# One kernel, a transformer with a recurrent layer: VectorE's side work in the first 16 steps placed anew

### What is the reference?

```python
def step(carry, x):
    h, stopped = carry
    stop = jnp.logical_or(stopped, jnp.mean(x) == 0)
    logits = jnp.concatenate([x, h]) @ W_attn.T + b_attn
    aw = jax.nn.softmax(logits)
    applied = aw @ enc
    comb = jax.nn.relu(jnp.concatenate([x, applied]) @ W_comb.T + b_comb)
    h_new = jnp.tanh(comb @ W_ih.T + b_ih + h @ W_hh.T + b_hh)
    out = h_new @ W_out.T + b_out
    out = jnp.where(stop, jnp.zeros_like(out), out)
    h = jnp.where(stop, h, h_new)
    return ((h, stop), out)
...
x = x + _L0_xcond_ref(_layernorm(x), cond_1024, ctx_1024, ...)          # the recurrence
x = x + _L0_ffn_ref(_layernorm(x), ...)                                 # 64 experts, 8 taken per row
x = x + _L1_xcond_ref(_layernorm(x), cond_1024[:, None, :], ctx_1024, ...)  # two attentions, gated FF
x = x + _L1_ffn_ref(_layernorm(x), ...)
```

### What does the change do?

The second low half of a pair of setup groups moves from place 1 to place 2. The check of one chunk's flags becomes one piece (scan, three additions, comparison) and is put in gaps 14, 39, 51 and 58. The output weights are split in gaps 35, 38, 39 and 42 instead of 27, 31, 35 and 37; the two left-over products `M` go ahead of the folded ones in each round of the order; the expert weights from the fourth piece to the ninth are split one step later.

```diff
@@ -441,7 +441,7 @@
         late_M = groups[n_folded:N_SETUP - 8]
         del groups[n_folded:]
         while late_M or folded:
-            for now in (folded[:2], late_M[:2]):
+            for now in (late_M[:2], folded[:2]):
                 if now:
                     paired.add(len(groups))
                     groups.extend(now)
@@ -480,14 +480,19 @@
 
             return slot + (slot % IDLE_GAPS == 3)
 
+        def low_gap(slot):
+
+            out = out_gap(slot)
+            return out + 1 if slot % IDLE_GAPS else out + 2
+
         def late_out(gap, low):
 
-            return [g for slot, g in LATE.items() if out_gap(slot) + low == gap and (splits(g) or not low)]
-
-
-        SPLITS = {4 * (c if c <= SHARED else c + 6) + 2: c for c in range(WEIGHTS)}
-
-        O_SPLIT = {27: 0, 31: 1, 35: 2, 37: 3}
+            return [g for slot, g in LATE.items() if (low_gap(slot) if low else out_gap(slot)) == gap and (splits(g) or not low)]
+
+
+        SPLITS = {4 * (c if c < 3 else c + 1 if c <= SHARED else c + 6) + 2: c for c in range(WEIGHTS)}
+
+        O_SPLIT = {35: 0, 38: 1, 39: 2, 42: 3}
 
         def o_raw(i):
             return raw_o[:, i // 2, 4 * (i % 2):4 * (i % 2) + 4, :]
@@ -510,9 +515,7 @@
 
 
         GAPS = IDLE_GAPS * SPC
-        STOPS = {9: ("scan", 0), 13: ("adds", 0), 15: ("flags", 0), 17: "sum0", 18: "count0", 21: "keep0",
-                 37: ("scan", 1), 41: ("adds", 1), 43: ("flags", 1), 45: ("scan", 2), 47: ("adds", 2), 49: ("flags", 2),
-                 53: ("scan", 3), 55: ("adds", 3), 57: ("flags", 3), 59: "sum", 61: "count", 62: "keep", GAPS + 9: "scales"}
+        STOPS = {14: 0, 15: "sum0", 16: "count0", 18: "keep0", 39: 1, 51: 2, 58: 3, 59: "sum", 61: "count", 62: "keep", GAPS + 9: "scales"}
 
         EARLY = {0: ("project",), 2: ("residual", "stats"), 6: ("x1T",), 10: ("xn2T",), 12: ("router",), 14: ("sig0",),
                  15: ("sig1", "sfc"), 16: ("halves",), 18: ("quarters", "pairs"), 20: ("top2",), 21: ("more",), 22: ("equal", "rank"),
@@ -1315,18 +1318,16 @@
 
             def stops(p):
 
-                b4 = scan.rearrange("p (n k x) -> p n k x", k=4, x=32)[:, :, :, 31]
-                if isinstance(p, tuple) and p[0] == "scan":
-                    dve.wait_ge(s["exact_ready"], (p[1] + 1) * 17)
+                if isinstance(p, int):
+                    dve.wait_ge(s["exact_ready"], (p + 1) * 17)
                     settle(V.tensor_tensor_scan(scan, blockmask[:, :],
-                                                cen[:, :, :].rearrange("p n d -> p (n d)")[:, p[1] * CT:(p[1] + 1) * CT],
+                                                cen[:, :, :].rearrange("p n d -> p (n d)")[:, p * CT:(p + 1) * CT],
                                                 0.0, mul, add))
-                elif isinstance(p, tuple) and p[0] == "adds":
+                    b4 = scan.rearrange("p (n k x) -> p n k x", k=4, x=32)[:, :, :, 31]
                     settle(V.tensor_tensor(bsum[:, 0, :], b4[:, :, 0], b4[:, :, 1], add))
                     settle(V.tensor_tensor(bsum[:, 1, :], bsum[:, 0, :], b4[:, :, 2], add))
                     settle(V.tensor_tensor(bsum[:, 0, :], bsum[:, 1, :], b4[:, :, 3], add))
-                elif isinstance(p, tuple):
-                    settle(V.tensor_scalar(flags[:, p[1] * TPC:(p[1] + 1) * TPC], bsum[:, 0, :], 0.0, None, ALU.is_equal))
+                    settle(V.tensor_scalar(flags[:, p * TPC:(p + 1) * TPC], bsum[:, 0, :], 0.0, None, ALU.is_equal))
                 elif p in ("sum0", "sum"):
                     c = slice(0, TPC if p == "sum0" else NT)
                     settle(V.tensor_tensor_scan(incl[:, c], blockmask[:, 1:1 + c.stop], flags[:, c], 0.0, mul, add))
```

### What does the profiler show before the change?

The page is one execution under the profiler, slowest core; times in us unless marked ns, Lnnn a source line. Parts: engine busy times, 40 slices in busy tenths (PEclk is TensorE's granted clock), DMA queues, the critical chain, the costliest instruction groups (busy, mean ns, idle before and its releaser), DMA issues. The chain is left out here.

```text
span 1024.3 us, 32088 instructions
## 1 busy us (share of the span) xinstructions
PE 908.9 (89%) x13472; PEld 717.0 (70%) x13472; DVE 739.2 (72%) x1834; ACT 479.2 (47%) x899; POOL 565.5 (55%) x516
## 2 busy tenths in 40 slices
PE   3478668999999999999998997999999999998886
PEld 3356556777878787778776875778777777777554
DVE  5666675776867677676769665877878778787665
ACT  2134322423232322323232225778787787877752
POOL 3588831334343433434354555767676876767673
PEclk9555555999999999999999998999999999999998
DMA  9212007342223232222233320000000000000001
GB/s 252 40 40 67 3 1 158 94 113 70 80 52 82 67 83 66 63 84 65 84 86 99 110 83 1 3 4 3 3 3 4 3 3 4 3 3 3 3 1 42
DMA packets 46532, 51.81 MB, mean 51 GB/s; under 512 B 22165, under 2 KB 37302, under 8 KB 46390
## 3 DMA queue, kind: packets, MB, share of 16 engines
q1 hardware_dynamic: 43472, 48.78, 18.4%
q10 hardware_dynamic: 2918, 1.01, 0.6%
HBM read 48.20 MB, written 1.57 MB: 49 GB/s over the span
## 5 line engine op out<-in xcount | busy, mean ns | idle before, releaser
L760 POOL TENSOR_TENSOR ex<-ex,xn 128x512 f32<-128x512 f32 x128 | 163.8, 1280 | 247.5 <-ACT thcb L1013 160.4
L1013 ACT ACTIVATE thcb<-ps 128x512 f32<-128x512 f32 x132 | 78.9, 598 | 204.6 <-PE ps L1873 198.7
L846 POOL TENSOR_TENSOR wu<-encC,wu 128x1024 f16<-128x1024 f32 x64 | 135.6, 2134 | 26.2 <-ACT encC L1091 26.1
L1888 PE MATMUL ps<-ex,wd 128*128 128x256 f32 x512 | 140.3, 396 | 1.3 <-POOL ex L760 0.9
L1439 DVE SCALAR_TENSOR_TENSOR ex<-thcb,ps 128x512 f32<-128x512 f32 x132 | 90.6, 686 | 49.3 <-ACT thcb L1013 44.5
L1873 PE MATMUL ps<-xnT,wg 128*128 128x256 f16 x768 | 106.5, 275 | 1.5 <-DVE ex L1445 1.4
L840 POOL TENSOR_TENSOR wd<-wd,a_sum 128x512 f32<-128x512 f32 x64 | 66.6, 1042 | 72.9 <-DVE a_sum L1570 72.7
L1873 PE MATMUL ps<-xnT,wu 128*128 128x256 f16 x768 | 106.1, 275 | 0.0
L1942 PE MATMUL ps<-wg,M 128*128 128x128 f16 x1536 | 97.4, 221 | 2.0 <-DVE wg L1539 2.0
L1942 PEld LDWEIGHTS ps<-wg,M 128*128 128x128 f16 x1536 | 92.3, 99 | 6.8 <-DVE wg L1539 2.4
L1813 PEld LDWEIGHTS ps<-eb,encC 128*128 128x128 f16 x3072 | 86.7, 98 | 14.1 <-DVE eb L1305 7.3
(11 more groups left out here) (335 smaller groups left out, 1767.4 us busy)
## 6 DMA issues: line engine op xcount, KB each, us to landing
xn<-coef_rows SPq DMA_DIRECT2D x128, 256.0 KB, 4.0
thcb<-in_L_ffn_Wg SPq DMA_DIRECT2D x8, 256.0 KB, 3.7
thcb<-in_L_ffn_Wu SPq DMA_DIRECT2D x8, 256.0 KB, 3.6
wd<-in_L_ffn_Wd SPq DMA_DIRECT2D x2, 1024.0 KB, 10.3
xtok<-in_x SPq DMA_DIRECT2D x4, 256.0 KB, 6.5
thcb<-in_ctx SPq DMA_DIRECT2D x2, 512.0 KB, 11.4
wu<-in_L_xcond_attn_wq SPq DMA_DIRECT2D x2, 512.0 KB, 11.0
wu<-in_L_xcond_attn_wk SPq DMA_DIRECT2D x2, 512.0 KB, 10.7
```

The costliest lines, as they stand in the source:

```text
L760: nc.gpsimd.tensor_tensor(hid[:, side(m, n), :], gu[:, side(m, n), :], other, ALU.mult)\
L846: nc.gpsimd.tensor_tensor(z[:, 1, 8 * u:8 * u + 8, :], a_Zc[:, u], z[:, 0, 8 * u:8 * u + 8, :], ALU.subtract)\
L1013: nc.scalar.activation(th[:, side(m, n), :], bank(side(m, n)), ACT.Tanh, scale=0.5 / WSCALE)\
L1888: last = mm(bank(5)[:, half * HT:(half + 1) * HT], wd[:, 2 * q + p, :], hid[:, side(m, n), p * HT:(p + 1) * HT], start=(n == 0 and p == 0) ...
```

### How long did it take before?

| what | us |
|---|---|
| measured, median of 3 (lowest to highest) | 1026.65 (1026.1 to 1031.74) |
| the profiled execution's own time | 1026.17 |
| its span in the trace | 1024.3 |
| PE, DVE, ACT, POOL busy | 908.9, 739.2, 479.2, 565.5 |

### Faster or slower?

Change in run time: -0.39%.

| | before | after |
|---|---|---|
| median of 20 runs each (lowest to highest), us | 1026.54 (1024.62 to 1031.91) | 1024.36 (1019.56 to 1027.92) |
| the profiled execution, us | 1026.17 | 1023.99 |
| its span, us | 1024.3 | 1022.1 |
| combination of step 0, start | 48.48 | 47.24 |
| from there to the combination of step 16 | 119.86 | 115.68 |

The ratio is 0.9961, 95% interval 0.9947 to 0.9975: 0.4% faster, 4.0 us of the 1026.5. The times of each kernel lie on two levels some 5 us apart: before, 13 of 20 runs at 1024.6 to 1026.7 and 7 at 1029.4 to 1031.9; after, 6 of 20 at 1019.6 to 1020.4 and 14 at 1023.2 to 1027.9. The median before falls on the lower level and the median after on the upper one, and so the two medians differ by less (2.2 us) than the ratio says. After, TensorE's mean granted clock was 0.925 to 0.927 in the six runs of the lower level and 0.916 to 0.922 in the others.

A forecast was written before the change was run, and what follows sets the result against it. Chunk 0 was taken as bound by the recurrence's chain (maximum, normalization, combination, tanh) with VectorE's side work in order between; 10 us gained less 3 to 4 lost, later chunks only shifting, gave 1020.0 us, range 1016.5 to 1023.5.

The forecast's parts named there:

- the 4.5 forecast: Chunk 0, ahead of the combination in steps 2 and 3: scan and slow additions leave, periods 8.28 and 8.27 fall to about 6.
- The gains: Chunk 0: 10 us in sum, from steps 2 and 3 (4.5), step 9 (2), steps 10 to 14 (3), small changes (0.5).
- small changes: Small changes elsewhere in chunk 0, claimed to give about 0.5 us.
- The losses: Chunk 0: 3 to 4 us in sum come back through work put behind the combination in steps 3, 9 and 14.
- the whole checks: Behind the combination: step 3 nothing gained or up to 1 us lost, step 9's next period 9 to 11 us, step 14 loses 1.7.
- steps 10 to 14 give about 3 us more: Chunk 0, steps 10 to 14: about 3 us gained without the second low half, scans and additions ahead of the combination.
- the unlikely other side: VectorE's small operations stretch beside GpSimd in two long checks, output weights reach step 10 late; each costs 4 us or more, ending at 1027.5.

### Why was the prediction right in direction and too high in size?

- **What sets chunk 0** (the first 16 steps of the recurrence) was read rightly: a step's chain of maximum, normalization, combination and tanh, with VectorE's side work in order between them. I had said that taking the zero-mean check's scan and additions away from ahead of the combination would bring the periods of steps 1 and 2 to about 6 us. They came down to 5.93 and 5.97 us from 8.28 and 8.27, 4.65 us against the 4.5 forecast. The main cause of the gain is that the place ahead of the combination was cleared: the combination's own wait for TensorE, which shows that no side work holds it, was seen in 14 of the 16 steps instead of 2. In steps 1 and 2 more than half of the gain is that additions and a scan which GpSimd stretched no longer stand in that place: with GpSimd's operations for the check cut to 4 of 128 columns in both kernels, the change is worth 2.09 us in these two steps. In steps 0 to 15 together it is worth 4.59 us then, against 4.18 with all of GpSimd's work.
- **Two moves clear it, and they don't add.** With the flag checks moved alone the stretch from step 0 to step 16 took 115.87 us, with the low halves moved alone 115.57, with everything 115.68, and 119.86 before. I had priced the checks as the main cause and the low half only beside them; each alone is enough for 4 us. In steps 1 and 2 they free the same place; in steps 8 to 13 each alone gains about 3 us (2.72 and 3.04), and the whole change only 0.61, because there step 9 took two output splits and a whole check behind its combination and step 12 met GpSimd.
- **The gains** were forecast at 10 us and were 10.54 in the shorter steps. That they agree so closely is in part luck: of the 3 us forecast in steps 10 to 14 the shorter ones of them gave 2.19, and steps 4 to 6 gave 1.65 where I had counted 0.5 for small changes. **The losses** were forecast at 3 to 4 us and were 6.36. In steps 3, 9 and 14 the whole checks cost 0.36, 0.74 and 1.64 us, near what I had said (nothing or up to 1, nothing to 2, 1.7); in a second trace of the same program it was 0.95, 2.28 and 1.64. Step 7 lost 0.73 us, which I hadn't counted and whose cause isn't shown, and the rest is step 12.
- **The step that failed is "steps 10 to 14 give about 3 us more".** Without the low half, scans and additions ahead of the combination, step 12 should have become shorter there; it took 11.12 us instead of 8.24, and steps 10 to 13 together took 0.69 us more than before (in the second trace 0.81 less, with step 12 at 8.86). Step 14 lost 1.64 us, which I had counted on its own. I had asked only whether anything waits for GpSimd, not what runs beside it. Before, the small operations of step 12 that choose the experts started 1.9 us behind the end of GpSimd's operations for the zero-mean check; the change moved them 9 us forward and GpSimd only 2, so they ran into it, and three of them took 1.0 to 1.2 us instead of 0.18. With GpSimd's operations cut to 4 of 128 columns the same step took 7.44 us. With only the low halves moved, GpSimd was done 0.5 us before these operations, and the step, without a check in it, took 7.59. I had named this stretching, but for the checks alone and as the unlikely other side.
- **The size.** I forecast 1020.0 us in a range to 1023.5, a gain of 6.6 us; the ratio of 0.9961 is a gain of 4.0, which applied to the 1026.65 us of before is 1022.6, inside the range, while the median of the 20 runs, 1024.36, lies above it. Most of my chance, 0.68, was on a gain over 0.5%; it was 0.4%. In chunk 0 the gain was 4.18 us in one trace and 3.04 in another of the same program.
- **What stays open.** With the flag checks moved alone, the low halves alone, or the output splits put back, the medians were 1019.5, 1019.7 and 1019.0 us, 4.2 to 5.4 us under the whole change (1024.4, and 1023.9 in ten more runs), though the stretch in chunk 0 was within 0.8 us of its first trace. Part is how the operations meet GpSimd, which shifted steps 9 and 12 by 1.5 and 2.3 us between two executions, and part is TensorE's clock in later stages, which differs between executions. Over all runs the upper of the two levels of times came in 15 of 65 runs before the change, in 20 of 30 with it, and in 3 of 18 of the three kernels just named, so how often it comes weighs on the gain of 4.0 us. The middle of the lower level went from 1026.1 to 1020.2 us and that of the upper from 1031.6 to 1024.9, 5.9 and 6.7 us, near the 6.6 forecast; but that lower answers to lower isn't shown, since the mean granted clock before on the lower level (0.917 to 0.924) is that of the upper level after (0.913 to 0.922). What makes the upper level more frequent isn't shown either.

### What carries over to other kernels?

Find the place in a recurrent step where the engine's side work holds the chain, and fill the idle time elsewhere first; but count the work already there, since several moves that clear one place can be worth little more than the best of them. When a change brings one engine forward, ask which independent stream stays where it is: here VectorE moved 9 us and GpSimd only 2, and small operations that had run alone met it. Compare step by step, because a gain of 10.5 us and a loss of 6.4 look like a small change in the total.

### What was not expected of the hardware?

- Small VectorE operations on SBUF beside GpSimd's (mostly 1.04 to 1.27 us each, 0.18 us apart) ended within 0.05 us of the end of GpSimd's operation: in step 12 they took 1.09, 1.21 and 1.03 us for work of 0.18. Low halves with one input in PSUM took 0.63 to 0.69 us in the first 16 steps, whatever GpSimd did. GpSimd's operations for the check cost 5.56 us of the 119.86 us of the kernel before (with them cut to 4 of 128 columns it was 114.30), though in that kernel nothing waited for their result.
- Two executions of the changed kernel met these in different patterns: step 9 took 9.79 and 11.33 us, step 12 11.12 and 8.86.
- TensorE's granted clock was 0.91 from 420 to 440 us in one execution and 1.00 in another of the same program; step 51 took 9.13 instead of 7.55 us. From 415 to 425 us, where the drop began, TensorE was busy 8.80 of 10 us in the one and 8.81 in the other, so its busy time there doesn't tell the two apart. The Trainium skill ("TensorE: Matmul & The Clock Gate", section "What's actually happening") says that a gate at TensorE's clock follows the engine's recent activity and passes half or all of it; the 0.50 of chunk 0 and the 1.00 of later chunks agree with its two levels.
